# Cross-attention on one core: heads in pairs on two row tiles of TensorE

## The chip, the cores and the metric

The kernel runs on one core of a Trainium2 chip. The metric is the device time of one execution in microseconds (us); less is better. In the profile PE is TensorE's matmuls, PEld its weight loads (which overlap matmuls), DVE is VectorE, ACT is ScalarE, POOL is GpSimd and SP is SyncE, which only issues DMA transfers; SPq and POOLq are the DMA queues of SyncE and GpSimd. L432 is line 432 of the kernel.

## The reference

Thirty-two batches; each has 56 query rows of 128 features and a context of 1500 rows of 128 features. 16 heads of 8 features.

```python
k = split_heads(ctx @ Wk + bk)
v = split_heads(ctx @ Wv + bv)
q = split_heads(layernorm(x) @ Wq + bq)
scores = einsum('bhqd,bhkd->bhqk', q, k) / sqrt(8)
attn = softmax(scores, axis=-1)
x = x + merge_heads(einsum('bhqk,bhkd->bhqd', attn, v)) @ Wo + bo
# feed-forward: one expert takes every row (gates are constant)
x = x + relu(layernorm(x) @ W1[1] + b1[1]) @ W2[1] + b2[1]
```

All is in float32. Most time goes into the attention, batch after batch; the feed-forward comes once, at the end.

## The kernel before

Keys and queries are each split into a high and a low part of type F32R, so that a product of three terms (high x high, high x low, low x high) has nearly the precision of float32 in one matmul. The 16 heads stand in four groups of four heads, 32 feature rows a group. For each group `k_pack` holds three terms of 32 rows and 32 rows of ones under them; `q_mx` holds the queries of a group spread out by head (`q_diag`, block-diagonal, made on GpSimd with a mask), `q_pack` the same with the negated maxima in the last 32 rows, so that the score matmul subtracts the row maximum.

The 1500 keys are 12 tiles of 125. A step of the loop (`step(b)`) does batch b's scores, exponentials and attention, and in the same step for later batches: transposes of the context and key projections of batch b+2, value projections and maxima of batch b+1. The step has four slots of three key tiles; the order on TensorE is written out by hand (`MX_PLACES`, `MX_COUNTS`, `T_AT`, `K_AT`, `V_AT`):

- `score` (L455): 24 halves of a key tile a step, each two matmuls of 128 rows x 125 key columns as weights and 224 columns streamed, alternating between two PSUM banks. Half n waits for the exponential n-2.
- `score_max` (L432): 24 maxima matmuls a step (pair of heads x third of the keys), 96 rows, 500 columns streamed, over three PSUM banks; VectorE's `reduce_max` (L793) empties each.
- `attend` (L470): probabilities times values, in blocks of three key tiles, on four 32-column tiles of the array.
- `transpose_ctx` (L401), `project_k` (L410), `project_v` (L420) in thirds; ScalarE stores the transposed context, the high part of the keys (L645) and the values (L631); VectorE the low part of the keys (L816).
- `turn_sums`, `spread_inverse` (L479, L487): the softmax sums of batch b-1.
- `shift_rows` (L440): the maxima, split into three bf16 terms on VectorE (`split_shift`, L799 to L811), are turned into rows; VectorE (L835) and ScalarE (L668) copy them into `q_pack`.

ScalarE does the exponentials (L622), 24 a step, half a key tile each. SyncE loads contexts (L234) and issues 24 key-pack transfers a step (L251). GpSimd makes `q_diag` (L318), issues 12 query-pack transfers (L332) and copies `q_pack` (L313). Ahead of the steps it fills the ones of `k_pack` (L297).

Of the kernel before, what the change touches and what calls it, by code (L numbers as in the profile page):

```python
# [28 lines left out]
def xattn_ffn_kernel(nc, x, ctx, Wk, bk, Wv, bv, Wq, bq, Wo, bo, W1, b1, W2, b2, out):  # L43
# [15 lines left out]
    HALF = 2 * GC  # L59
    MX = PAIRS * UN  # L60
# [12 lines left out]
    ST = 3  # L73
    SLOTS = KT // ST
    SU = 2 * ST
    LAST = SLOTS - 1
    RING = 2 * ST
    EARLY, LATE = 0, 1
    T_AT = {(0, EARLY): (0, 1), (0, LATE): (2,)}
    K_AT = {(1, EARLY): (0,), (1, LATE): (1,), (2, EARLY): (2,)}  # L80
    V_AT = {(2, LATE): (0,), (LAST, EARLY): (1,), (LAST, LATE): (2,)}


    MX_PLACES = (1, "sums", "attend", 2, 3, "early", 4, 5, "late")
    MX_COUNTS = ((0, 0, 0, 1, 1, 1, 1, 1, 1), (1, 0, 1, 1, 1, 0, 1, 1, 1), (1, 0, 1, 1, 1, 1, 1, 1, 0),
                 (1, 1, 1, 1, 0, 0, 0, 0, 0))
    MX_FIRST = [sum(sum(c) for c in MX_COUNTS[:s]) for s in range(SLOTS + 1)]
    assert MX_FIRST[-1] == MX
    K_LO_AT = {(1, 5): 0, (2, 0): 1, (2, 5): 2}
    O_AT = {0: 0, 1: 1, 2: 2}  # L90
    PARTS = ((0, 2), (2, UN))

    with ExitStack() as es:
# [8 lines left out]
        ctx_t = sb("ctx_t", [D, 2, SK])  # L102
        k_hi = sb("k_hi", [D, SK], F32R)
# [4 lines left out]
        q_diag = sb("q_diag", [D, 2, HG, SQ], F32R)  # L108
        q_mx = sb("q_mx", [3 * R, 2, G, GC], F32R)
        q_pack = sb("q_pack", [128, 2, G, GC], F32R)  # L110
# [4 lines left out]
        mx = sb("mx", [PC, PAIRS, UN])  # L115
        neg_max = sb("neg_max", [PC, PAIRS])
        rest1 = sb("rest1", [PC, PAIRS])
        rest2 = sb("rest2", [PC, PAIRS])
        shift = sb("shift", [PC, PAIRS, R], BF16)
# [16 lines left out]
        mask_parts = sb("mask_parts", [128, HG, G])  # L136
        head_mask = sb("head_mask", [128, HG])
# [3 lines left out]
        wk_sb, wv_sb, wq_sb, wo_sb = (sb(n, [D, D]) for n in ("wk_sb", "wv_sb", "wq_sb", "wo_sb"))  # L141
# [7 lines left out]
        S_BANK = (0, 1)  # L149
        X_BANK = (2, 3, 4)  # L150
        O_BANK = 5
        A_BANK, B_BANK = 6, 7
        T_UNIT, K_UNIT, V_UNIT = (A_BANK, B_BANK, A_BANK), (B_BANK, A_BANK, B_BANK), 3 * (A_BANK,)

        OUT_BANK = X_BANK[1:] + (A_BANK, B_BANK)
        HID_BANK = (S_BANK, (X_BANK[0], O_BANK))
# [4 lines left out]
        ident_cast, mask_made, k_ones_made = sem("ident_cast"), sem("mask_made"), sem("k_ones_made")  # L161
# [7 lines left out]
        ctx_transposed, ctxt_stored = sem("ctx_transposed"), sem("ctxt_stored")  # L169
        k_projected, k_hi_stored, k_lo_stored = sem("k_projected"), sem("k_hi_stored"), sem("k_lo_stored")  # L170
        gate = sem("gate")
        q_diag_made, q_copied, k_pack_ready = sem("q_diag_made"), sem("q_copied"), sem("k_pack_ready")
        q_packed = [sem(f"q_packed{g}") for g in range(G)]
        k_packed = [[sem(f"k_packed{part}_{g}") for g in range(G)] for part in range(len(PARTS))]
        v_projected, v_stored = sem("v_projected"), sem("v_stored")
        max_scored, max_reduced = sem("max_scored"), sem("max_reduced")
        shift_step, shift_split = sem("shift_step"), sem("shift_split")
        shift_rowed, shift_stored = sem("shift_rowed"), [sem("shift_stored0"), sem("shift_stored1")]
        scored, exped, av_done = sem("scored"), sem("exped"), sem("av_done")
        acc_stored, sums_turned, sums_inverted, inverse_spread, attn_picked, attn_stored = (  # L180
            sem(n) for n in ("acc_stored", "sums_turned", "sums_inverted", "inverse_spread", "attn_picked", "attn_stored"))
# [4 lines left out]
        N_QK, N_W = 4, 9  # L186
        PACKS = 3
# [6 lines left out]
        row = lambda v: v.rearrange("(o n) -> o n", o=1)  # L194

        def inside(b, d=0):

            return not isinstance(b.n, int) or 0 <= b.n + d < B

        def shift_copy(b1_, half):  # L200

            return (q_pack[3 * R:128, b1_.par, 2 * half:2 * half + 2],
                    ps[3 * R:128, X_BANK[half], 0:HALF].rearrange("p (g c) -> p g c", g=2))

        def steps(eng, step, last=2, after_first=lambda: None):

            step(Batch(-1, 0))
            after_first()
            for n in (-1, 0, 1):
                step(Batch(n // 2, n % 2))  # L210
            with eng.Fori(1, (B - last) // 2) as k:
                step(Batch(k, 0))
                step(Batch(k, 1))
            for n in range(B - last, B):
                step(Batch(n // 2, n % 2))

        block = es.enter_context(nc.Block())

        @block.sync
        def _(sp):  # L220
            sp.dma_start(x_sb[:], x_dram).then_inc(x_loaded, 16)
            for dst, src in ((wq_sb, Wq), (bq_sb, col(bq)), (wk_sb, Wk), (bk_sb, col(bk))):
                sp.dma_start(dst[:], src).then_inc(qk_loaded, 16)
# [9 lines left out]
            def load_ctx(b):  # L233
                sp.dma_start(ctx_rows[:, b.par], ctx_dram[b.n]).then_inc(ctx_loaded[b.par], 16)  # L234

            def step(b):
# [4 lines left out]
                if not inside(b, 2):  # L241
                    return
# [664 lines left out]
```

## Time and profile before

| what | value |
|---|---|
| time, median of 3 runs | 860.12 us (859.45 to 861.3) |
| profiled execution, span from its first to its last instruction | 858.9 us (it has no other time of its own on record; the median of the runs is 1.2 us above it) |
| PE matmul busy | 828.9 us, 97% |
| PE weight loads busy | 685.2 us, 80% |
| VectorE busy | 682.5 us, 79% |
| ScalarE busy | 553.9 us, 64% |
| GpSimd busy | 267.3 us, 31% |
| mean granted TensorE clock, share of full speed | 0.992 |
| chain that ended last, share of TensorE | 94% |

Busy times count an instruction from its start to its modelled end. Matmuls are pipelined, so several can be in flight; the cost of a piece is read from the distance of starts.

### The profile page before, as it was taken

The numbers are of one execution on the slowest core, as the hardware profiler recorded it, in microseconds if no ns is written. First come the engines' busy times: TensorE is split into PE (matmuls) and PEld (weight loads), VectorE is DVE, ScalarE is ACT, GpSimd is POOL, SyncE is SP. The second block draws the span as 40 slices with busy tenths as digits, with TensorE's granted clock in tenths as the row PEclk, the third lists the DMA queues.
The fourth block names the chain that finished last, engine by engine and source line by source line (L and its number), as shares of the span: only waits on it lengthen the run. The fifth ranks groups of instructions, "written<-read, shape, count | busy, mean of one in ns | idle before, by whom it ended". The sixth has DMA issues, their size and how long they took to land.

```text
span 858.9 us, 29928 instructions
## 1 busy us (share of the span) xinstructions
PE 828.9 (97%) x10448; PEld 685.2 (80%) x10448; DVE 682.5 (79%) x1354; ACT 553.9 (64%) x1116; POOL 267.3 (31%) x506
## 2 busy tenths in 40 slices
PE   2889999999999999999999999999999999999998
PEld 1467888888888888888888888888888888888876
DVE  6677888787888888788888888888887878888855
ACT  1536666666766676767666767666667676766663
POOL 6632223333322233333222333332233333222000
PEclk9989999999999999999999999999999999999999
DMA  4565555455555544655555456555554555554101
GB/s 139 140 173 124 144 139 139 130 151 139 144 136 140 139 129 131 153 140 142 136 141 135 131 134 151 140 141 136 143 133 129 141 146 142 140 137 109 37 3 44
DMA packets 58719, 112.11 MB, mean 131 GB/s; under 512 B 19490, under 2 KB 42404, under 8 KB 58692
## 3 DMA queue, kind: packets, MB, share of 16 engines
q1 hardware_dynamic: 46404, 100.72, 45.7%
q0 software_dynamic: 12288, 11.03, 5.2%
q8 instruction: 17, 0.28, 0.1%
q14 instruction: 10, 0.08, 0.0%
HBM read 26.02 MB, written 0.92 MB: 31 GB/s over the span
## 4 chain that ended last, share of the span: by engine, by line
PE 94%; DVE 3%; DMA 1%; ACT 1%; issue 0%; POOL 0%; SPq 0%; POOLq 0%; ACTq 0%
PE ps L432 23%; PE ps L455 20%; PE ps L470 19%; PE ps L420 10%; PE ps L410 9%; PE ps L401 5%; PE ps L440 2%; PE ps L487 2%; DMA k_pack<-k_lo 1%; PE ps L479 1%; DVE mx L793 1%; PE ps L567 1%; PE ps L575 1%; DVE ident_bf L746 1%; PE ps L361 1%
## 5 line engine op out<-in xcount | busy, mean ns | idle before, releaser
L793 DVE TENSOR_REDUCE mx<-ps 112x1 f32<-112x500 f32 x768 | 475.0, 670 | 50.3 <-PE ps L432 44.4
L622 ACT ACTIVATE probs<-ps 125x448 f32<-125x448 f32 x768 | 378.8, 550 | 194.8 <-PE ps L455 193.9
L432 PE MATMUL ps<-k_pack,q_mx 96*112 96x500 f32 x768 | 357.5, 467 | 3.8 <-DVE mx L793 2.4
L455 PEld LDWEIGHTS ps<-q_pack,k_pack 128*125 128x125 f32 x1536 | 265.1, 189 | 47.7 <-ACT probs L622 24.4
L455 PE MATMUL ps<-q_pack,k_pack 128*125 128x224 f32 x1536 | 287.0, 279 | 1.7 <-ACT probs L622 1.7
L332 POOL DMA_DIRECT2D q_mx<-q_diag x384 | 189.8, 502 | 30.0 <-POOL q_diag L318 22.4
L313 POOL CAST q_pack<-q_mx 96x896 fp32r<-96x896 f32 x32 | 29.7, 927 | 490.8 <-PE ps L455 480.4
L432 PEld LDWEIGHTS ps<-k_pack,q_mx 96*112 96x112 f32 x768 | 136.3, 178 | 53.3 <-DVE mx L793 31.0
L470 PE MATMUL ps<-probs,v_ext 125*32 125x112 f32 (+1 forms) x6144 | 173.7, 261 | 0.0
L470 PEld LDWEIGHTS ps<-probs,v_ext 125*32 125x32 f32 (+1 forms) x6144 | 141.3, 104 | 26.6 <-issue 22.4
L420 PE MATMUL ps<-wv_sb,ctx_t 128*125 128x128 f32 x768 | 103.1, 277 | 0.0
L410 PE MATMUL ps<-ctx_t,wk_sb 128*128 128x500 f32 x192 | 97.2, 589 | 0.7 <-DVE k_lo L816 0.7
L420 PEld LDWEIGHTS ps<-wv_sb,ctx_t 128*125 128x125 f32 x768 | 91.5, 188 | 3.0
L645 ACT ACTIVATE k_hi<-ps,bk_sb 128x500 fp32r<-128x500 f32 x96 | 65.3, 680 | 38.1 <-PE ps L410 38.1
L816 DVE SCALAR_TENSOR_TENSOR k_lo<-ps,bk_sb,k_hi 128x500 fp32r<-128x500 f32 x96 | 70.5, 735 | 24.3 <-ACT k_hi L645 22.3
L631 ACT COPY v_ext<-ps 125x512 f32<-125x512 f32 x96 | 56.4, 587 | 27.9 <-PE ps L420 26.4
L637 ACT COPY ctx_t<-ps 128x500 f32<-128x500 f32 x96 | 53.4, 587 | 9.2 <-PE ps L401 5.7
L401 PE MATMUL ps<-ident,ctx_rows 125*128 125x125 f32 x384 | 54.8, 282 | 0.0
L401 PEld LDWEIGHTS ps<-ident,ctx_rows 125*128 125x128 f32 x384 | 46.6, 148 | 3.9 <-issue 1.5
L773 DVE COPY acc_sb<-ps 128x224 f32<-128x224 f32 x32 | 12.5, 392 | 41.8 <-PE ps L470 41.8
L410 PEld LDWEIGHTS ps<-ctx_t,wk_sb 128*128 128x128 f32 x192 | 32.1, 193 | 3.6 <-DVE k_lo L816 1.5
L835 DVE CAST q_pack<-ps 32x448 fp32r<-32x448 f32 x32 | 20.1, 629 | 16.7 <-PE ps L440 16.7
(81 smaller groups left out, 363.1 us busy)
## 6 DMA issues: line engine op xcount, KB each, us to landing
k_pack<-k_hi SPq DMA_DIRECT2D x256, 125.0 KB, 2.3
ctx_rows<-in_ctx_dram SPq DMA_DIRECT2D x32, 750.0 KB
k_pack<-k_lo SPq DMA_DIRECT2D x128, 125.0 KB, 2.3
k_pack<-k_hi SPq DMA_DIRECT2D x256, 62.5 KB, 2.0
q_mx<-q_diag POOLq DMA_DIRECT2D x384, 28.0 KB, 1.9
k_pack<-k_lo SPq DMA_DIRECT2D x128, 62.5 KB, 2.0
x_sb<-in_x_dram SPq DMA_DIRECT2D x1, 896.0 KB, 5.4
out_dram<-xn SPq DMA_DIRECT2D x3, 256.0 KB, 2.3
```

Of the source, the lines that this page charges most:

```text
L332: pool.dma_start(q_mx[R * term:R * term + R, b2_.par, g].bitcast(F32), q_diag[R * g:R * g + R, part].rearrange("p i q -> p (i q)").bitcast ...
L401: last = nc.tensor.transpose(ps[:, bank, KP * s:KP * s + KP], ctx_rows[:, b2_.par, UT * u + s], ident[0:KP, 0:KP])
L410: mm(ps[:, K_UNIT[u], 0:UC], wk_sb[:], ctx_t[:, b2_.par, UC * u:UC * u + UC], start=True, stop=True).then_inc(k_projected, 1)
L420: last = mm(ps[0:KP, V_UNIT[u], D * s:D * s + D], ctx_t[:, b1_.par, KP * t:KP * t + KP], wv_sb[:], start=True, stop=True)
L432: mm(ps[0:PC, X_BANK[n % len(X_BANK)], 0:UC], q_mx[:, b1_.par, p // 2, PC * (p % 2):PC * (p % 2) + PC], k_pack[0:3 * R, b1_.par, p // 2, U ...
L455: last = mm(ps[0:KP, S_BANK[half], GC * g:GC * g + GC], k_pack[:, b.par, 2 * half + g, KP * t:KP * t + KP], q_pack[:, b.par, 2 * half + g] ...
L470: last = mm(ps[R * j:R * j + hi - lo, O_BANK, PC * i:PC * i + PC], v_ext[:, b.par, t, j, lo:hi], probs[0:KP, 2 * (t % RING) + j // 2, GC * ...
L622: nc.scalar.activation(probs[0:KP, 2 * (t % RING) + half], ps[0:KP, S_BANK[half], 0:HALF], ACT.Exp, scale=SCALE).then_inc(exped, 1)
L631: copy(dst, src).then_inc(v_stored, 1)
L645: nc.scalar.activation(k_hi[:, UC * u:UC * u + UC], ps[:, K_UNIT[u], 0:UC], ACT.Identity, bias=bk_sb[:]).then_inc(k_hi_stored, 1)
L793: vec.tensor_reduce(mx[:, n % PAIRS, n // PAIRS:n // PAIRS + 1], ps[0:PC, X_BANK[n % len(X_BANK)], 0:UC], AX.X, ALU.max).then_inc(max_redu ...
L816: vec.scalar_tensor_tensor(k_lo[:, cols], ps[:, K_UNIT[u], 0:UC], bk_sb[:], k_hi[:, cols].bitcast(F32), ALU.add, ALU.subtract).then_inc(k_ ...
```

## The change

Scores and maxima go from one group of four heads on 128 or 96 rows to two heads on 64 rows, on two row tiles of the array (rows 0 to 63 and 64 to 127). The feature rows are put into another order for it by rearranging `Wq`, `Wk` and their biases at the start. Of the 64 rows 16 are ones, and three times 16 hold the three terms. `q_diag` is now filled by 12 small transfers straight from the queries (no mask, no `q_mx`), and `q_pack` is made by a matmul with the identity over `q_diag` onto which the shift is accumulated (`add_shift`), stored by ScalarE in one copy.

The step has 12 score slots of a whole key tile. Maxima come two matmuls a slot, three slots ahead (the last three slots work for batch b+2). All PSUM work beside scores and attention takes turns over four banks (`P_BANK`): each use has a place in an order of 36 a step (`X_AT`, `AT`), waits until the use four places before it is emptied, and has one semaphore a bank for filled and for emptied. Scores have three banks instead of two. ScalarE stores the whole keys (`k_full`), GpSimd splits them into high and low part, and SyncE packs them in thirds, six transfers each. `split_shift` stands at the start of a step's last group.

```diff
+    S_BANK = (0, 1, 2)
+    P_BANK = (3, 4, 5, 6)
+    X_AT = (0, 2, 5, 8, 10, 14, 17, 19, 24, 27, 29, 33)
+    AT = {"t0": 4, "k0": 7, "t1": 12, "sum": 13, "k1": 16, "t2": 21, "v0": 22, "inv": 23, "k2": 26,
+          "v1": 31, "q": 32, "v2": 35}
...
+            def pack_keys(bp, u):
+                sp.wait_ge(k_split, 2 * (UN * bp.n + u + 1))
...
+                    sp.wait_ge(scored, 2 * KT * (bp.n - 2) + 2 * UT * (u + 1))
...
+                for j in range(J):
+                    for term, k in enumerate((k_hi, k_hi, k_lo)):
+                        lo = RT * j + TERM * (1 + term)
+                        sp.dma_start(k_pack[lo:lo + TERM, bp.par, :, cols].bitcast(F32),
+                                     k[RT * j:RT * j + RT, cols].bitcast(F32)).then_inc(k_packed[u], 16)
...
             for par in range(2):
-                nc.gpsimd.memset(k_pack[3 * R:128, par].bitcast(F32), 1.0).then_inc(k_ones_made, 1)
+                for j in range(J):
+                    nc.gpsimd.memset(k_pack[RT * j:RT * j + TERM, par].bitcast(F32), 1.0).then_inc(k_ones_made, 1)
...
+            def pack_queries(b, b2_):
+                if inside(b):
+                    pool.wait_ge(filled[AT["q"] % NP], earlier(b.plus(-1), AT["q"]) + 1)
+                for j in range(J):
+                    for a in range(2):
+                        for term, q in enumerate((q_hi, q_lo, q_hi)):
+                            lo = RT * j + TERM * (1 + term) + DH * a
+                            pool.dma_start(
+                                q_diag[lo:lo + DH, b2_.par, :, SQ * a:SQ * a + SQ].bitcast(F32),
...
+            def split_keys(b, b2_, u):
+                pool.wait_ge(emptied[AT[K_JOB[u]] % NP], earlier(b, AT[K_JOB[u]]) + 1)
...
+                nc.gpsimd.tensor_copy(k_hi[:, cols], k_full[:, cols]).then_inc(k_split, 1)
+                nc.gpsimd.tensor_tensor(k_lo[:, cols], k_full[:, cols], k_hi[:, cols].bitcast(F32),
+                                        ALU.subtract).then_inc(k_split, 1)
...
+            def score_max(b, s):
+                bx, n = maxima_of(b, s)
+                c, g = n // G, n % G
...
+                for j in range(J):
+                    bank = free_bank(b, at + j)
+                    mm(ps[0:PC, bank, 0:UC], q_diag[RT * j:RT * j + RT, bx.par, g],
+                       k_pack[RT * j:RT * j + RT, bx.par, g, UC * c:UC * c + UC],
+                       start=True, stop=True).then_inc(filled[(at + j) % NP], 1)
...
+            def add_shift(b, b1_):
+                bank = free_bank(b, at)
+                mm(ps[:, bank, 0:HALF], ident_r[:], q_diag[:, b1_.par].rearrange("p g c -> p (g c)"),
+                   start=True, stop=False, skip_group_check=True)
+                pe.wait_ge(shift_split, b1_.n + 1)
+                for g in range(G):
+                    last = mm(ps[:, bank, PC * g:PC * g + PC], shift[:, g].rearrange("p j r -> p (j r)"),
+                              ident_bf[0:PC, 0:PC], start=False, stop=(g == G - 1), skip_group_check=True)
...
-            def score(b, n):
...
+            def score(b, t):
...
+                if t or inside(b, -1):
+                    pe.wait_ge(exped, 2 * KT * b.n + 2 * t - 1)
+                for g in range(G):
+                    for j in range(J):
+                        last = mm(ps[0:KP, S_BANK[(2 * t + j) % 3], PC * g:PC * g + PC],
+                                  k_pack[RT * j:RT * j + RT, b.par, g, KP * t:KP * t + KP],
+                                  q_pack[RT * j:RT * j + RT, b.par, g], start=True, stop=True)
+                        if g == G - 1:
+                            last.then_inc(scored, 1)
...
+                def score_slot(s):
+                    if inside(b):
+                        score(b, s)
+                    if has_maxima(b, s):
+                        score_max(b, s)
...
+                for group in range(GROUPS):
+                    score_slot(ST * group)
+                    score_slot(ST * group + 1)
+                    if group < UN and inside(b, 2):
+                        transpose_ctx(b, b2_, group)
+                    if group == 1 and inside(b, -1):
...
+                        turn_sums(bank, filled[AT["sum"] % NP])
+                    if group >= 2 and inside(b, 1):
+                        project_v(b, b1_, group - 2)
+                    if group == 2 and inside(b, -1):
...
+                        spread_inverse(bank, filled[AT["inv"] % NP])
+                    if group == GROUPS - 1 and inside(b, 1):
+                        add_shift(b, b1_)
+                    if group == 0 and inside(b, -1):
+                        attend(bm, GROUPS - 1)
+                    if group and inside(b):
+                        attend(b, group - 1)
+                    score_slot(ST * group + 2)
+                    if group < UN and inside(b, 2):
+                        project_k(b, b2_, group)
+                    if group == GROUPS - 1 and inside(b, 1):
+                        project_v(b, b1_, 2)
...
+                    if inside(b):
+                        for n in range(4):
+                            exponent(b, 2 * ST * group + n)
...
+                    if inside(b):
+                        for n in (4, 5):
+                            exponent(b, 2 * ST * group + n)
...
+                for group in range(GROUPS):
+                    if group == GROUPS - 1:
+                        before_maxima()
+                        if inside(b, 1):
+                            split_shift(b, b1_)
+                    maxima(ST * group)
+                    maxima(ST * group + 1)
```

The last part of the diff is VectorE's order; the part ahead of it is ScalarE's, where the stores of the group's transposes and values stand between the two lots of exponentials and the store of its keys behind the second.

## Rows read from the trace of the kernel before

**Rows 1.** The page, parts 1 and 4: span, busy time by engine, the last chain.

```profile
span 858.9 us, 29928 instructions
...
PE 828.9 (97%) x10448; PEld 685.2 (80%) x10448; DVE 682.5 (79%) x1354; ACT 553.9 (64%) x1116; POOL 267.3 (31%) x506
...
PE 94%; DVE 3%; DMA 1%; ACT 1%; issue 0%; POOL 0%; SPq 0%; POOLq 0%; ACTq 0%
```

**Rows 2.** Line L835 alone: count, durations in ns, first and last start (us).

```profile
L835 DVE CAST q_pack<-ps x32: 629/629/631, 53.3 to 816.4; 32x448 fp32r<-32x448 f32 x32
```

**Rows 3.** TensorE in order of time around an attend block: start us, busy us.

```profile
407.27 0.39 PE L432 MATMUL ps<-k_pack,q_mx 96*112 96x500 f32 x1
407.59 1.36 PE L470 MATMUL ps<-probs,v_ext 125*32 125x112 f32 x48
408.88 0.49 PE L432 MATMUL ps<-k_pack,q_mx 96*112 96x500 f32 x1
409.20 0.38 PE L455 MATMUL ps<-q_pack,k_pack 128*125 128x224 f32 x2
409.42 0.40 PE L432 MATMUL ps<-k_pack,q_mx 96*112 96x500 f32 x1
409.65 0.38 PE L455 MATMUL ps<-q_pack,k_pack 128*125 128x224 f32 x2
```

**Rows 4.** TensorE in order of time around a key projection.

```profile
411.38 0.38 PE L455 MATMUL ps<-q_pack,k_pack 128*125 128x224 f32 x2
411.59 1.01 PE L410 MATMUL ps<-ctx_t,wk_sb 128*128 128x500 f32 x2
...
412.67 0.39 PE L455 MATMUL ps<-q_pack,k_pack 128*125 128x224 f32 x2
```

**Rows 5.** Groups by line and shape: busy us, mean ns | idle before, releasers.

```profile
L622 ACT ACTIVATE probs<-ps 125x448 f32<-125x448 f32 x768 | 378.8, 550 | 194.8 <-PE ps L455 193.9
L455 PEld LDWEIGHTS ps<-q_pack,k_pack 128*125 128x125 f32 x1536 | 265.1, 189 | 47.7 <-ACT probs L622 24.4 <-issue 1.3
L332 POOL DMA_DIRECT2D q_mx<-q_diag x384 | 189.8, 502 | 30.0 <-POOL q_diag L318 22.4 <-issue 7.4
...
L432 PEld LDWEIGHTS ps<-k_pack,q_mx 96*112 96x112 f32 x768 | 136.3, 178 | 53.3 <-DVE mx L793 31.0 <-issue 21.2 <-DVE rows_all L766 0.7
...
L440 PE MATMUL ps<-ident_bf,shift 112*32 112x112 bf16 x256 | 18.1, 214 | 2.2 <-DVE shift L811 2.2
L318 POOL TENSOR_TENSOR q_diag<-q_hi,head_mask 128x224 fp32r<-128x224 f32 x32 | 17.7, 554 | 6.2 <-DVE q_lo L756 6.2
...
L479 PEld LDWEIGHTS ps<-sum_sel,acc_sb 128*112 128x112 f32 x128 | 17.4, 177 | 1.2 <-DVE attn L788 0.8
...
L297 POOL MEMSET k_pack<- 32x6000 f32 x2 | 10.2, 5135 | 0.1
```

**Rows 6.** Order of time, all engines: handovers between TensorE, ScalarE and VectorE.

```profile
409.40 1.26 DVE L793 TENSOR_REDUCE mx<-ps 112x1 f32<-112x500 f32 x2 [0.74 <-PE ps L432]
...
409.69 0.98 ACT L622 ACTIVATE probs<-ps 125x448 f32<-125x448 f32 x2 [1.49 <-PE ps L455]
...
422.52 0.98 ACT L622 ACTIVATE probs<-ps 125x448 f32<-125x448 f32 x2 [2.03 <-PE ps L455]
422.95 0.18 DVE L799 TENSOR_REDUCE neg_max<-mx 112x8 f32<-112x24 f32 x1
...
423.26 0.77 PE L455 MATMUL ps<-q_pack,k_pack 128*125 128x224 f32 x4
...
424.10 0.18 DVE L811 CAST shift<-rest 112x8 bf16<-112x8 f32 x1
```

**Rows 7.** Order of time in the prologue: the first maxima matmuls.

```profile
33.19 1.07 PE L432 MATMUL ps<-k_pack,q_mx 96*112 96x500 f32 x3 [0.52 <-DVE rows_all L766]
```

**Rows 8.** SyncE's queue in order of time, and the page's DMA issues (KB each, median us to landing).

```profile
442.65 1.22 SPq L251 DMA_DIRECT2D k_pack<-k_hi  x2
...
k_pack<-k_hi SPq DMA_DIRECT2D x256, 125.0 KB, 2.3
```

More of the change, by code:

```diff
@@ L194, in xattn_ffn_kernel, with steps @@
         row = lambda v: v.rearrange("(o n) -> o n", o=1)
+        turned_bias = lambda v: v.rearrange("(g e d o) -> e d g o", g=G, e=4, o=1)
         def inside(b, d=0):
             return not isinstance(b.n, int) or 0 <= b.n + d < B
[L200 to L208, printed above, removed]
+        def steps(eng, step, last=2, before_maxima=lambda: None):
+            step(Batch(-1, 0), before_maxima)
             for n in (-1, 0, 1):
@@ L344, in _, with step @@
+            def step(b, before_maxima=lambda: None):
+                b2_ = b.plus(2)
+                if inside(b, 2):
+                    pack_queries(b, b2_)
+                    for u in range(UN):
+                        split_keys(b, b2_, u)
+                before_maxima()
+            steps(pool, step, before_maxima=lambda: pool.wait_ge(q_lo_stored, NQ))
         @block.tensor
@@ L464, in attend @@
+            def attend(b, group):
+                pe.wait_ge(exped, 2 * KT * b.n + 2 * ST * (group + 1))
+                if group == 0:
+                    for job in (V_JOB[0], V_JOB[2]):
+                        pe.wait_ge(emptied[AT[job] % NP], earlier(b.plus(-1), AT[job]) + 1)
                     if inside(b, -1):
                         pe.wait_ge(acc_stored, b.n)
[L466 to L472 removed]
@@ L473, in attend @@
-                last.then_inc(av_done, 1)
-            def turn_sums(bm):
-                pe.wait_ge(acc_stored, bm.n + 1)
+                for t in range(ST * group, ST * group + ST):
+                    for i in (1, 0):
+                        lo, hi = PAIR_COLS[i]
+                        for g in range(G):
+                            last = mm(ps[R * g:R * g + hi - lo, O_BANK, PC * i:PC * i + PC],
+                                      v_ext[:, b.par, t, g, lo:hi],
+                                      probs[0:KP, 2 * (t % RING) + i, PC * g:PC * g + PC],
+                                      start=(t == 0 and i == 1), stop=(t == KT - 1), skip_group_check=True)
+                    last.then_inc(av_done, 1)
@@ L543, in _ @@
+            pe.wait_ge(weights_turned, 2)
             pe.wait_ge(qk_loaded, 16 * N_QK)
             queries(0, 1)
-            steps(pe, step, after_first=rest)
-            end = Batch((B - 1) // 2, (B - 1) % 2)
-            for t in range(KT - ST, KT):
-                attend(end, t)
+            pe.wait_ge(k_ones_made, 2 * J)
+            steps(pe, step, before_maxima=rest)
+            attend(Batch((B - 1) // 2, (B - 1) % 2), GROUPS - 1)
             pe.wait_ge(attn_stored, B - 1)
@@ L682, in _ @@
             act.wait_ge(acc_zeroed, 1)
-            steps(act, step, after_first=rest)
+            steps(act, step, before_maxima=rest)
             act.wait_ge(w_loaded, 16 * N_W)
```

614 lines of the change are left out of this document (272 added, 342 removed).

## The prediction

> **What bounds the kernel now.** I read the page first, its chain of waits second, then TensorE's instructions in order of time through one step, and last the latencies between engines. The page gives TensorE 97% of the span and the chain that ended last 94% on it [rows 1]: the reader is to see that a step is as long as TensorE's program. A step is 24.61 us: the 32 copies of L835, one per step, run from 53.3 to 816.4 us [rows 2]. The order of time shows what each piece costs, from one start to the next [rows 3, 4]. A score block of half a key tile (two matmuls, called S below) takes 0.22 us (409.20 to 409.42), a maxima matmul (M) 0.23 (409.42 to 409.65). The attend block lies between two M; 407.27 to 409.20 is 1.93 us, and less two M (0.46) it is 1.47. The M ahead of it and the M behind it take 0.32 instead of 0.23, so going into and out of its 32-column tiles costs about 0.1 us each time. A key projection is 1.29 (411.38 to 412.67) less one S and one M, 0.85. The unhindered costs of S, M and attend add up to 24 x 0.22 + 24 x 0.23 + 4 x 1.47 = 16.7 of the 24.6 us, and the change touches the first two.
>
> What limits S is the weight load: two of its matmuls stand 0.11 us apart, and a load of 125 columns is the longest of its group; loads go by columns, not by rows (96 rows x 112 columns 178 ns, 128 rows x 112 columns 177, 128 x 125 columns 189) [rows 5]. Between the blocks VectorE and ScalarE have air: two maxima reductions take 1.26 us, two exponentials 0.98 [rows 6], so of each slot (one key tile, 24.61 / 12 = 2.05 us) they fill well under it.
>
> **The change, part by part, per step.** The terms are differences against 24.61 us.
>
> *Maxima.* 24 matmuls become 24 on two row tiles, 64 rows each, in pairs. No row of the trace shows two row tiles at once. Bounds: a pair runs side by side (0.23) or one behind the other (0.46). The nearest row is the attend block, whose four column tiles run side by side: its 48 matmuls of 112 columns start within 1.29 us, 27 ns apart [rows 3], against 0.05 at the least (0.22 / 2 x 112 / 224) if each had to stream alone. I take side by side: 12 x 0.23 = 2.76 against 5.52, -2.76.
>
> *Scores.* 48 matmuls of 224 columns become 96 of 112, each with its own load of 125 columns. Halving the rows makes no load shorter [rows 5], and it takes twice as many. Bounds for a key tile (8 matmuls): two row tiles loading side by side, 4 x 0.108 = 0.43; one load behind the other, 8 x 0.108 = 0.86. Before it was 2 x 0.22 = 0.44. I take 0.43 by the same neighbour: 12 x 0.43 against 5.28, -0.12. So the scores gain nothing, although the array streams half as long.
>
> *Switches of tiling.* Scores and maxima now use another tiling than the context transposes and the key and value projections. Each group of three slots goes from row tiles to whole rows ahead of the transposes (in the last group ahead of a value projection), and to whole rows and back around the last projection: three more switches. The attend block's two were there before. At 0.1 us each as at the attend block [rows 3], 4 x 3 x 0.1 = +1.2; bounds 0 and 0.2 each. The Trainium skill ("TensorEngine Tiling (Array Packing)", Tiling Modes, Key Properties) says that a change of tiling mode drains TensorE, though moving to another tile of the same mode does not. The trace agrees with 0.1 us at each end of the attend block, and by the rule this term stands rather than falls to 0.
>
> *The new wait.* Before, halves alternated, and a projection, a transposition or the attend block lay between. Now the whole of slot t+1's score waits for the first exponential of slot t (`exped >= 2t-1`, three score banks), and between the first and second slot of each group lies only one pair of maxima. The loop: the last matmul for the first bank starts 3 x 0.108 = 0.32 after the slot's first; a matmul of 112 columns is 0.21 to its end [rows 5]; ScalarE starts 0.11 after that (the pair of 409.20 ends at 409.58, the exponential starts at 409.69) [rows 3, 6]; it takes 0.55 [rows 5]; TensorE goes on 0.15 later. That last figure: four score matmuls unheld are busy 0.38 + 0.22 = 0.60; those of 423.26 took 0.77, so the third was 0.17 late, at 423.65, and the exponential that it waited for ended at 423.50 [rows 6]. Behind the waiting score stands TensorE's whole program, and VectorE waits for the maxima in it. Sum 0.32 + 0.21 + 0.11 + 0.55 + 0.15 = 1.34. TensorE fills 0.43 + 0.23 = 0.66 of it: 0.68 idle, four times a step, +2.72. The loop from the second slot to the third is covered by transposes and attend (over 1.9), and from the third to the next group by a projection (0.43 + 0.23 + 0.1 + 0.85 + 0.1 = 1.71 against 1.34).
>
> *Last group.* Its first value projection takes the bank that this group's first maxima filled, and VectorE reduces those only after `split_shift`, which now stands first in the group. The pair of slot 8 starts 0.23 + 1.05 = 1.28 ahead of the group; VectorE starts 0.52 after a maxima matmul (408.88 to 409.40) [rows 3, 6] and takes 0.63 each, so it is done 0.50 into the group; the split chain takes 1.33 (422.95 to 424.28) [rows 6], the next reduction 0.63: 2.5, and with 0.1 for the two handovers 2.6. TensorE is there at 1.34 + 0.66 + 0.1 = 2.1: +0.5. Bounds 0 and 1.0. The query block (one 448-column matmul and four small ones) replaces the shift rows: even.
>
> *At nothing.* VectorE loses three key corrections and a copy per step; it was not the bound. GpSimd takes the split: two operations of 500 columns, at no more than 2.5 ns a column (554 / 224 [rows 5]) 2.5 us a third. The cover: the first third is projected at the end of the first group, a quarter of a step of 26.2 or 6.6 us into it, split at 9.1, packed by six transfers (two issues take 1.22, and 2.3 to landing [rows 8]: 6 us) at 15, and wanted by the maxima of slot 9, three quarters in, at 19.6. Ahead of the split in GpSimd's order stand 12 query transfers (0.5 each, 6 us [rows 5]) that start 3 us before the step; ahead in SyncE's queue the last third of the previous batch and the context load, both gone by 7 us. Without that cover of 4 us each further us would be one a step.
>
> *Prologue.* The ones in the key pack are four fills instead of two, of 6000 elements each, 5.1 us [rows 5]: GpSimd is free at 26 instead of 15 us, then issues 6 us of query transfers and 2.5 us of split, and six packs land 6 us later: first maxima near 40 us instead of 33.19 [rows 7]. VectorE's backlog ahead of the first score is about as long, so +6 once.
>
> *Sum.* -2.76 - 0.12 + 1.2 + 2.72 + 0.5 = +1.54 us a step; 31 steps, +48; with the prologue +54. The profiled span of 858.9 becomes 913, and with the 1.2 us by which the median of the runs stands above that span, 914.
>
> **The rivals.** *Loads cost half (faster).* If a load into 64 rows took half as long, a slot's score would be 0.22: the loop shrinks by 0.16 and the two other slots of a group by 0.21 each, 2.3 us a step: -0.8 x 31 + 6 = -19, so 841. It decides from the point where the net 1.74 us a step (the 1.54 and the prologue's 6 / 31) is paid: 1.74 / 4 = 0.43 of the 1.18 us of score work in a group's loop and slots, so below 0.27 us a slot. For it: that is what half an array suggests. Against it: loads of 96 and of 128 rows are equally long [rows 5]. The Trainium skill ("TensorEngine Tiling (Array Packing)", Overview, Theoretical Speedup) gives up to 2x for contractions of at most 64 rows; by that rule scores would come out as in this rival. No row here shows it.
>
> *Loads don't overlap (much slower).* The change then does not do what it says for the scores: 0.86 a slot, the loop grows by 0.33 and the other two slots by 0.43, 4.8 a step: 914 + 148 = 1062. If the streams don't overlap either, 0.23 more in two slots of three, 1.8 a step, gives about 1120. For it: the loads of two row tiles are 125 columns each, and no row shows two at once. Against it: the attend block's tiles run side by side.
>
> *No wait, or free switches.* If switches cost nothing, 914 - 37 = 877; at 0.2 each, 951. Without the last group's wait 898, with twice that wait 930. None alone reaches 860.
>
> **How the numbers follow.** The forecast, row tiles side by side with the gaps, has 0.62, and its own range is 877 to 951; loads at half price 0.18 (about 841); an end within 0.2% of before, between these two, 0.04; loads that queue 0.16. Less than 0.2% cannot be told from no change on this kernel. The predicted time is 914. The range from 836 to 970 leaves out the queueing loads and 0.04 at the low end. Faster 0.18, same 0.04, slower 0.62 + 0.16 = 0.78.
>
> **What would show it.** Steps of 26.2 us; score matmuls in blocks of eight, 0.43 us long; in the list of waits, TensorE on the exponentials for about 4 x 0.68 x 31 = 84 us, always at the second slot of a group; VectorE's share down to about two thirds; first maxima near 40 us. The prediction is wrong if score blocks take under 0.27 or over 0.5 us, if the second slot starts less than 1.1 us after the first, or if TensorE waits for VectorE's banks or for key packs instead.

## The result and the profile after

The changed kernel takes 1143.88 us (median of 4 runs, 1138.58 to 1151.62) against 859.93 for the kernel before beside it: ratio 1.3306, 95% interval 1.3274 to 1.3337. The forecast was 914 (836 to 970): the sign is right, the size is not.

The page of the changed kernel: span, busy time by engine, the last chain, one group by line, two DMA issues (KB each, median us to landing). Compare [rows 1, 8].

```profile
span 1143.2 us, 31777 instructions
...
PE 912.3 (80%) x11888; PEld 672.9 (59%) x11888; DVE 644.5 (56%) x1228; ACT 565.8 (49%) x1116; POOL 412.8 (36%) x602
...
PE 44%; DMA 30%; SPq 8%; POOL 6%; issue 4%; ACT 4%; DVE 3%; POOLq 0%; ACTq 0%; DVEq 0%
...
L429 PE MATMUL ps<-k_pack,q_diag 64*112 64x500 f32 x768 | 192.9, 484 | 146.5 <-DMA k_pack<-k_lo 132.3
...
k_pack<-k_hi SPq DMA_DIRECT2D x384, 125.0 KB, 4.8
...
k_pack<-k_lo SPq DMA_DIRECT2D x192, 125.0 KB, 5.9
```

TensorE fell from 94% to 44% of the last chain, and DMA rose from 1% to 30%. The key packs of 125 KB land in 4.8 and 5.9 us; those of 125 KB before landed in 2.3. The copy of `q_pack` (once a step, as L835 in [rows 2]) gives the length of a step:

```profile
L651 ACT CAST q_pack<-ps x32: 532/532/539, 83.8 to 1094.2; 128x448 fp32r<-128x448 f32 x32
```

(1094.2 - 83.8) / 31 = 32.59 us instead of 24.61: 31 x 7.98 = 247 of the 284 us that the span grew; 37 lie outside the steps. TensorE's waits (us in total, times, longest):

```profile
PE ps L429 <- DMA k_pack<-k_lo: 132.3, 29, 5.3
PE ps L451 <- ACT probs L619: 45.1, 101, 0.6
```

The first line is one wait in nearly every step (27 of the 29 fall into the 31 steps, 129.5 us). It is seen in TensorE's order of time (start, busy time, in brackets the idle time ahead and what ended it; compare [rows 3, 4]); slot 0 of this step is the score of 506.18, slot 9 that of 525.67:

```profile
506.18 0.65 PE L451 MATMUL ps<-q_pack,k_pack 64*125 64x112 f32 x8
506.66 0.43 PE L429 MATMUL ps<-k_pack,q_diag 64*112 64x500 f32 x2
507.53 0.64 PE L451 MATMUL ps<-q_pack,k_pack 64*125 64x112 f32 x8 [0.44 <-ACT probs L619]
...
525.67 0.65 PE L451 MATMUL ps<-q_pack,k_pack 64*125 64x112 f32 x8
531.12 0.84 PE L429 MATMUL ps<-k_pack,q_diag 64*112 64x500 f32 x2 [4.81 <-DMA k_pack<-k_lo]
531.68 1.00 PE L451 MATMUL ps<-q_pack,k_pack 64*125 64x112 f32 x8
```

The maxima of slot 9 are the first to want the first third of batch b+2's keys. The chain that ended last shows how that third came there:

```profile
512.34 0.69 ACT k_full L645
...
513.94 1.26 POOL k_lo L341
...
515.44 0.55 SPq L259
...
518.60 12.48 DMA k_pack<-k_lo
...
531.12 0.84 PE ps L429 x2
```

From the last of the six issues to the landing 12.48 us pass. Ahead in the queue are six packs of the batch before and the context load (`ctx_rows`), behind it, from 521.63, six of the second third (SyncE in order of time):

```profile
508.18 0.60 SPq L259 DMA_DIRECT2D k_pack<-k_lo  x1
509.15 0.27 SPq L239 DMA_DIRECT2D ctx_rows<-in_ctx_dram  x1
515.44 1.18 SPq L259 DMA_DIRECT2D k_pack<-k_hi  x2
```

Four stretches (length, busy us of PE, PEld, DVE, ACT, POOL, granted clock, DMA share, GB/s):

```profile
499.70:505.10 5.40, 5.40 (x73) 4.51 (x71) 1.75 (x4) 1.79 (x5) 1.69 (x4) 0.65 0.01 2
...
518.00:526.00 8.00, 7.56 (x104) 5.35 (x104) 4.92 (x9) 4.88 (x11) 1.86 (x2) 1.00 0.90 130
...
529.00:531.00 2.00, 0.00 (x0) 0.00 (x0) 0.00 (x0) 0.00 (x0) 0.00 (x0) 0.96 0.32 73
531.00:533.10 2.10, 1.98 (x12) 1.56 (x12) 1.18 (x2) 0.38 (x1) 0.00 (x0) 0.50 0.22 53
```

Two things are to be seen. While packs run, the DMA engines are 0.90 busy and move 130 GB/s. And the wait costs twice: after 4.8 us without work TensorE goes on at the lower of its two clock levels (0.50, 1.2 instead of 2.4 GHz), and the stretch that follows the wait of the step before is granted 0.65. There the attend block takes 1.76 us from start to start instead of 1.29.

VectorE's split of the maxima, in the step's last group, beside GpSimd's split of the keys (all engines in order of time; compare the 0.18 us cast in [rows 6]):

```profile
526.73 0.60 POOL L339 CAST k_hi<-k_full 128x500 fp32r<-128x500 f32 x1 [5.32 <-ACT k_full L645]
526.77 0.60 DVE L818 CAST shift<-rest 112x8 bf16<-112x8 f32 x1
527.41 1.27 POOL L341 TENSOR_TENSOR k_lo<-k_full,k_hi 128x500 fp32r<-128x500 f32 x1
527.61 1.11 DVE L822 CAST shift<-rest 112x8 bf16<-112x8 f32 x1
```

Each of the two slow casts ends with the GpSimd operation beside it (527.37 and 527.33, 528.72 and 528.68). In the changed kernel this hides behind the wait for the packs.

### The profile page after: what moved, and what is told of

Same layout as the page of the kernel before. It is cut to its first block, busy times and chain, and to the rows that moved or that the text cites. A ratio compares the mean times of both kernels' runs of the same rounds, so it can differ in the third digit from the quotient of the medians.

```text
span 1143.2 us, 31777 instructions
## 1 busy us (share of the span) xinstructions
PE 912.3 (80%) x11888; PEld 672.9 (59%) x11888; DVE 644.5 (56%) x1228; ACT 565.8 (49%) x1116; POOL 412.8 (36%) x602
## 3 DMA queue, kind: packets, MB, share of 16 engines
HBM read 26.02 MB, written 0.92 MB: 24 GB/s over the span
## 4 chain that ended last, share of the span: by engine, by line
PE 44%; DMA 30%; SPq 8%; POOL 6%; issue 4%; ACT 4%; DVE 3%; POOLq 0%; ACTq 0%; DVEq 0%
DMA k_pack<-k_lo 30%; PE ps L451 10%; PE ps L468 9%; PE ps L415 9%; SPq L259 8%; PE ps L429 6%; PE ps L407 3%; POOL k_lo L341 3%; ACT probs L619 2%; PE ps L399 2%; POOL q_diag L328 2%; ACT k_full L645 2%; POOL k_hi L339 1%; PE ps L440 1%; DVE xn L736 1%
## 5 line engine op out<-in xcount | busy, mean ns | idle before, releaser
L451 PEld LDWEIGHTS ps<-q_pack,k_pack 64*125 64x125 f32 x3072 | 216.9, 195 | 171.2 <-ACT probs L619 143.4
L429 PE MATMUL ps<-k_pack,q_diag 64*112 64x500 f32 x768 | 192.9, 484 | 146.5 <-DMA k_pack<-k_lo 132.3
L451 PE MATMUL ps<-q_pack,k_pack 64*125 64x112 f32 x3072 | 259.6, 289 | 45.4 <-ACT probs L619 45.1
L328 POOL DMA_DIRECT2D q_diag<-q_hi x256 | 140.6, 550 | 254.3 <-PE ps L440 231.5
L339 POOL CAST k_hi<-k_full 128x500 fp32r<-128x500 f32 x96 | 57.8, 602 | 377.7 <-ACT k_full L645 377.5
L429 PEld LDWEIGHTS ps<-k_pack,q_diag 64*112 64x112 f32 x768 | 80.4, 193 | 158.0 <-DMA k_pack<-k_lo 136.1
L415 PE MATMUL ps<-wv_sb,ctx_t 128*125 128x128 f32 x768 | 136.0, 332 | 3.2 <-DVE mx L803 3.2
L341 POOL TENSOR_TENSOR k_lo<-k_full,k_hi 128x500 fp32r<-128x500 f32 x96 | 120.5, 1255 | 7.8
L645 ACT ACTIVATE k_full<-ps,bk_sb 128x500 f32<-128x500 f32 x96 | 65.0, 678 | 47.4 <-PE ps L407 47.4
L328 POOL DMA_DIRECT2D q_diag<-q_lo x128 | 70.0, 547 | 8.6
L399 PEld LDWEIGHTS ps<-ident,ctx_rows 125*128 125x128 f32 x384 | 41.9, 145 | 25.5 <-issue 24.8
```

What stands on the lines that cost most here:

```text
L328: pool.dma_start(q_diag[lo:lo + DH, b2_.par, :, SQ * a:SQ * a + SQ].bitcast(F32), q[RT * j + R * a:RT * j + R * a + R, bass.ds(b2_.n, 1), ...
L341: nc.gpsimd.tensor_tensor(k_lo[:, cols], k_full[:, cols], k_hi[:, cols].bitcast(F32), ALU.subtract).then_inc(k_split, 1)
L399: last = nc.tensor.transpose(ps[:, bank, KP * s:KP * s + KP], ctx_rows[:, b2_.par, UT * u + s], ident[0:KP, 0:KP])
L415: last = mm(ps[0:KP, bank, D * s:D * s + D], ctx_t[:, b1_.par, KP * t:KP * t + KP], wv_sb[:], start=True, stop=True)
L429: mm(ps[0:PC, bank, 0:UC], q_diag[RT * j:RT * j + RT, bx.par, g], k_pack[RT * j:RT * j + RT, bx.par, g, UC * c:UC * c + UC], start=True, s ...
L451: last = mm(ps[0:KP, S_BANK[(2 * t + j) % 3], PC * g:PC * g + PC], k_pack[RT * j:RT * j + RT, b.par, g, KP * t:KP * t + KP], q_pack[RT * j ...
```

## The experiments

Steps below are the distance from the first to the last `q_pack` copy over 31, as above. The kernel before took 859.4 to 860.9 beside each. Where no ratio is given, the time is that of one run.

### Why the packs are late

**e1: packs into 32 partitions.**

```diff
+                        to = k_pack[lo:lo + TERM, bp.par, :, cols]
+                        if inside(bp, -2):
+                            lo, g = RT * j + (32, 32, 0)[term], (0, 2, 0)[term]
+                            to = k_pack[lo:lo + 32, bp.par, g:g + 2, cols]
```

> After the first two batches every key pack is written into 32 partitions x 2 groups instead of 16 x 4: same bytes, same 2000-byte runs, same number of transfers and waits (the packed keys are then not the right ones). Theory A, the narrow destination makes the packs slow: landing falls from 4.8 to 5.9 us to under 3.5, TensorE's wait for the first third (4.9 us a step) goes, the clock stays up, 910 to 940 us. Theory B, the context load in front of them in the queue is what they wait for: landing stays over 4 us for those behind it, 1050 to 1140. Theory C, runs of 2000 instead of 4000 bytes are the cost: no change, 1140.

Measured: 981.01, step 27.39; packs land in 3.6 and 3.7 us, and TensorE's wait for them is 3.2 us in all. So the number of partitions that a pack writes matters. The wait goes as theory A said, but the time is 41 us over its range, and the packs still land later than the 2.3 us before.

**e2: the context load in two parts, 112 and 13 partitions.**

```diff
-                sp.dma_start(ctx_rows[:, b.par], ctx_dram[b.n]).then_inc(ctx_loaded[b.par], 16)
+                for lo, hi in ((0, 112), (112, KP)):
+                    sp.dma_start(ctx_rows[lo:hi, b.par], ctx_dram[b.n, lo:hi]).then_inc(ctx_loaded[b.par], 16)
```

> The context load of a batch is issued as two transfers, 112 and 13 partitions, instead of one of 125. Theory B: alone, the load keeps the DMA engines only about a third busy, so it sits on a few of them and the packs behind it wait on those; spread over all it is gone in 2 to 3 us and the first third lands in time, 910 to 950 us. Theory A alone or C: the packs stay as slow as they are, TensorE still waits, 1100 to 1140.

Measured: 973.76 (ratio 1.132, 1.1277 to 1.1362), step 27.39, wait for packs 1.0 us in all, though they still land in 4.5 and 5.0 us. Splitting the context load alone saves 170 us; the time is still 24 us over theory B's range.

**e3: the context load behind the first third's packs.**

```diff
+                if inside(b, 2):
+                    pack_keys(b2_, 0)
...
-                    pack_keys(b2_, 0)
```

> The context load is issued behind the first third's packs instead of ahead of them. Theory B: the first third lands in time, but now the second third stands behind the load and is wanted three slots later, so a part of the wait comes back there: 960 to 1100 us. Theory A or C: 1120 to 1140, the wait stays at the first third.

Measured: 1181.07, step 34.06, over every range that was expected. The wait does not go, it moves to the second third's packs, at slot 1 of the next step (TensorE's waits):

```profile
PE ps L430 <- DMA k_pack<-k_lo: 138.0, 31, 11.0
```

**e4: packs of 25 instead of 500 columns.**

```diff
+                if inside(bp, -2):
+                    cols = slice(UC * u, UC * u + 25)
```

> After the first two batches each key pack moves only 25 of its 500 columns (the keys in the pack are then mostly stale); issues, waits and all engine work stay. All theories of slow packs: TensorE waits for no pack, and the sum of the prediction without that wait is tested: steps of 26.2 us, 914 us. If the row tiles, the switches or the gap after the first slot cost more than was forecast, over 950.

Measured: 976.54, step 27.15; these packs land in 1.8 us and nothing waits for them. So even packs that cost next to nothing leave 62 us above the forecast: there is a second cause. It is in TensorE's and VectorE's order of time in the last group:

```profile
517.12 1.14 PE L417 MATMUL ps<-wv_sb,ctx_t 128*125 128x128 f32 x8 [1.42 <-DVE mx L805]
```

```profile
514.54 0.60 DVE L820 CAST shift<-rest 112x8 bf16<-112x8 f32 x1
...
515.38 1.12 DVE L824 CAST shift<-rest 112x8 bf16<-112x8 f32 x1
516.40 2.42 DVE L805 TENSOR_REDUCE mx<-ps 112x1 f32<-112x500 f32 x4
```

The slow casts hold up the reductions, the reductions a bank, the bank the value projection. This is one of the steps with the longer wait; over all steps it is 26.4 us in 30 waits.

**e8: the kernel before with e2's context load.** The same two-part edit on the other kernel.

> The kernel before with the two-part context load. In it no wait for a pack stands on TensorE's path, so both theories of slow packs expect no change: 858 to 861 us. If spreading the load helped by itself, it would show here as some us less.

Measured: 859.62 beside 859.38. There the one-part load costs nothing; what e2 saves belongs to the change.

### What is left without the packs' wait

All of these carry e2's context load.

**e7: GpSimd holds the last third's split until VectorE's split is done.**

```diff
+                    if u == 2:
+                        pool.wait_ge(shift_split, b2_.n)
```

> The two-part context load, and GpSimd splits the last third of the keys only after VectorE's split of the maxima is done. Theory, the two small conversions of that chain (0.39 and 0.66 us on average instead of 0.19) are held back by the GpSimd operation beside them: they fall to 0.19, the wait for a bank ahead of the value projection of the last group shrinks by 0.8 to 1.4 us a step, 930 to 950 us. Rival, they are slow for another reason: no change, 970 to 976.

Measured: 942.75, 31 us less than e2, step 26.41. The third cast of the chain takes 0.18 us again (VectorE's order of time):

```profile
519.95 0.18 DVE L825 CAST shift<-rest 112x8 bf16<-112x8 f32 x1
```

**e6: the packs' ones by two fills over all partitions instead of four over 16.**

```diff
-                for j in range(J):
-                    nc.gpsimd.memset(k_pack[RT * j:RT * j + TERM, par].bitcast(F32), 1.0).then_inc(k_ones_made, 1)
+                nc.gpsimd.memset(k_pack[:, par].bitcast(F32), 1.0).then_inc(k_ones_made, 1)
```

> The two-part context load, and the ones of the key pack are filled by two fills over all 128 partitions instead of four over 16 (6000 elements a partition each). Theory, the fills on GpSimd hold back the normalisation on VectorE, which ran 12.8 us beside them: 10 us of filling less let TensorE's first work start 8 to 10 us earlier, 963 to 966 us against 973.8. Rival, the start is bound by the loads or by the query transfers: 971 to 974.

Measured: 957.55, 16 us less than e2 and 5 below what was expected; 9 us of it lie ahead of the first `q_pack` copy (66.4 us instead of 75.6), the rest in the steps (27.17 instead of 27.39). The first maxima come at 40.76 us instead of 49.64. VectorE's normalisation of the queries takes 3.68 us; beside the four fills it took 12.74.

**e5: transposes and a value projection between a group's first two slots**, with the order of the banks (`X_AT`, `AT`) to match.

```diff
-                    score_slot(ST * group + 1)
                     if group < UN and inside(b, 2):
                         transpose_ctx(b, b2_, group)
+                    if group == GROUPS - 1 and inside(b, 1):
+                        project_v(b, b1_, 1)
+                    score_slot(ST * group + 1)
```

> The two-part context load of e2, and TensorE's order changed: each group's transposes (in the last group its first value projection) go between the group's first and second slot instead of behind the second, with their places in the bank order. Theory, the wait for the first exponential is idle time that other work can fill: the steps lose three times about 0.6 us and the last group's wait for a bank moves to the query block, 27.9 to about 25.4 us, 890 to 910 us. Rival, TensorE is busy there all the same (a drain or loads that the row tiles need) and the work only moves: 960 to 975.

Measured: 969.74, a miss; step 27.32. The first groups get shorter, but the slow casts now hold up a pair of maxima, and the attend block behind it runs at the low clock (granted 0.50, 2.47 us busy instead of 1.36).

**e9: e5, e6 and e7 together**, and `add_shift` behind the last group's attend block.

> All repairs together on the changed kernel: context rows loaded as 112 and 13 partitions, the packs' ones filled over 128 partitions at once, the last third's GpSimd split held until the two short casts of the batch's shift are done, the transposes one slot earlier and the first value projection put between the two score slots, and the shift of the queries' block added after the attend block of the last group. Theory (the change lost its time in the key packs' cover, in GpSimd slowing VectorE's short casts, and in the idle TensorE spots that lower the clock; the score block itself is no faster and no slower than before): a step of 24.9 to 25.3 us, of which TensorE's own work is nearly all, and a prologue 5 to 8 us longer than before: 875 to 895, slower than before all the same, because the mode switches (64-row and 128-row work in turn) take back what the narrower maxima gain. Rival (the change is good once its waits are gone): below 860. Rival (the wait of the second slot for the exponentials simply moves): 930 to 945, as when only the split was held.

Measured: 902.01 (ratio 1.0509, 1.0461 to 1.0557), 7 above what I expected, step 25.41; some 0.35 us a step is TensorE waiting for a store of ScalarE.

**e10: e9 with another order on ScalarE.**

```diff
-                        for n in range(4):
+                        for n in (0, 1):
                             exponent(b, 2 * ST * group + n)
...
+                    if inside(b):
+                        for n in (2, 3):
+                            exponent(b, 2 * ST * group + n)
```

> The kernel with all repairs, and ScalarE's order in a group changed: two exponentials, the store of the context's transposes (in the last group the store of a value projection), two exponentials, the other stores, two exponentials; in the other order four exponentials come first. Theory (TensorE's fillers between the slots wait for ScalarE's stores, or the stores delay the last exponentials): about 10 us less than the kernel with all repairs, 870 to 885. Rival (ScalarE's order is of no matter, TensorE sets the step): within 3 us of it.

Measured: 886.72 (ratio 1.0304, 1.0271 to 1.0336), 2 above the theory's range, step 24.90. In the step from 505.97 to 530.93 TensorE has no wait at all (a stretch of its order of time):

```profile
507.26 0.65 PE L453 MATMUL ps<-q_pack,k_pack 64*125 64x112 f32 x8
507.74 0.43 PE L431 MATMUL ps<-k_pack,q_diag 64*112 64x500 f32 x2
508.11 1.10 PE L409 MATMUL ps<-ctx_t,wk_sb 128*128 128x500 f32 x2
509.14 0.65 PE L453 MATMUL ps<-q_pack,k_pack 64*125 64x112 f32 x8
```

With every gap closed, a step still takes 0.3 us more than before. Its pieces, from start to start: a score block 0.48, a pair of maxima 0.37, a key projection 1.03.

### Two row tiles and the change of tiling

**e11: the score loop turned, first the four matmuls of one row tile, then the four of the other** (on e7).

```diff
-                for g in range(G):
-                    for j in range(J):
+                for j in range(J):
+                    for g in range(G):
```

> The kernel with the two-part context load and the held split (942.75), with the score loop turned: the four matmuls of one head on one 64-row tile, then the four of the other, where the changed kernel alternates between the two row tiles. Nothing else differs. Theory (two row tiles overlap only if matmuls for them follow each other): the score block goes from 0.43 to about 0.86 us, six blocks a step, 2.5 to 3.4 us a step over 31 steps: 1020 to 1045. Rival (loads by their 125 columns set the block anyway, so that order is of no matter): 940 to 946.

Measured: 941.99, as e7. A block still takes 0.48 us to the pair behind it (485.66 to 486.14):

```profile
485.66 0.65 PE L454 MATMUL ps<-q_pack,k_pack 64*125 64x112 f32 x8
486.14 0.44 PE L432 MATMUL ps<-k_pack,q_diag 64*112 64x500 f32 x2
```

My theory here was wrong: the two row tiles work side by side in either order. The single records show it: the eight loads start in pairs, 13 ns apart within a pair (3 ns in the changed kernel), and the pairs 0.107 us apart in both. So a 64-row load is not half as long; two of them run at once.

**e12 and e13: e10 with one small matmul more in each slot**, of 64 rows (the slot's own tiling) or of 128.

```diff
+                    if j == 0 and inside(b):
+                        mm(ps[0:PC, bank, 0:32], ident_r[0:64, 0:PC], ident_r[0:64, 0:32],
+                           start=True, stop=True, skip_group_check=True)
```

> The kernel with all repairs and the new order on ScalarE (886.72), and one small matmul more in each slot, between the score block and the pair of maxima: 64 rows by 112 columns of weights, 32 columns streamed, into the bank that the pair then overwrites. It stays in the tiling of its neighbours. Both theories: a load more on the path, 0.10 to 0.12 us a slot, 12 a step, 37 to 46 us: 923 to 933. It is the zero mark for the next kernel.

> As the kernel before it, but the small matmul has 128 rows, so that TensorE goes from row tiles to whole rows and back in each slot: 24 changes of tiling more a step and nothing else. Theory (the mis-sized term is the switch: about 0.15 us each way instead of the 0.10 read at the attend block, and ten round trips a step instead of six): 0.30 us a slot more than the 64-row twin, 3.6 a step, 110 to 120 us: 1035 to 1050. Forecast's price (0.1 each): 77 more, about 1005. Rival (a change of tiling costs nothing, and the step of 24.9 us comes from something else): the same as the twin, within 5 us.

Measured: 952.86 and 1121.55, both over all that was expected. One slot of each tells the price (TensorE's order of time, first e12, then e13):

```profile
502.45 0.64 PE L456 MATMUL ps<-q_pack,k_pack 64*125 64x112 f32 x8
502.93 0.22 PE L432 MATMUL ps<-ident_r 64*112 64x32 f32 x1
502.94 0.53 PE L434 MATMUL ps<-k_pack,q_diag 64*112 64x500 f32 x2
503.39 0.65 PE L401 MATMUL ps<-ident,ctx_rows 125*128 125x125 f32 x4
```

```profile
502.48 0.64 PE L456 MATMUL ps<-q_pack,k_pack 64*125 64x112 f32 x8
503.06 0.27 PE L432 MATMUL ps<-ident_r 128*112 128x32 f32 x1
503.26 0.48 PE L434 MATMUL ps<-k_pack,q_diag 64*112 64x500 f32 x2
503.67 1.14 PE L417 MATMUL ps<-wv_sb,ctx_t 128*125 128x128 f32 x8
```

From score block to the next piece it is 0.94 and 1.19 us: 0.25 for a round trip to whole rows and back. The usual step is 26.0 us in e12 (25 of 31) and 28.94 in e13 (16 of 31): (28.94 - 26.02) / 12 = 0.243, or 0.12 each way, between the forecast's 0.10 and my 0.15. The rest of both times is not this price: some steps, 4 of 31 in e12 and 10 in e13, are 6 to 19 us longer. The last section comes back to them.

## Why the prediction was wrong, step by step

**The step that failed** is "At nothing", its cover for the key packs. Its times held up to the issue: the first third's projection is done 5.9 us into the step (forecast 6.6), its split at 9.0 (9.1), and it is wanted at 20.0 (19.6). But the six packs, which I had land by 15, landed at 24.9 (531.08 less 506.18). Two terms failed. I carried the landing time of [rows 8] over, 2.3 us for a pack of 125 KB, though the change turns these packs from 32 partitions to 16. And I had the context load ahead of them in the queue gone by 7 us, with no row for it: in the trace its first packet starts at 512.18 and its last at 523.30, 17 us into the step. No rival of the prediction carried late packs; only its last sign of being wrong, TensorE waiting for key packs, named what came. The price for lost cover, "each further us would be one a step", was low too, because of the clock behind the wait: from e2 to the changed kernel a step grows by 5.2 us, with 4.2 of wait for packs in it (129.5 / 31).

The lateness has two causes that only together do harm. Packs into 16 partitions are slow: the trace's packets of 2000 bytes took 206 ns in the mean, 167 into 32 partitions (e1), where the packs land in 3.6 us instead of 4.8. This agrees with the Trainium skill ("SBUF — State Buffer", Door 1: The DMA port swizzle), by which a transfer's bandwidth hangs on how many of the 16 ports its partitions reach; by its table 16 partitions in a row reach four and 32 eight. A pack of 125 KB was also 32 packets of 4000 bytes before (284 ns each) and is 64 of 2000 now, in e1 too; what this adds no run shows, but without the narrow writes it does not make TensorE wait.

And the context load is long on few engines: while it runs alone the DMA share is 0.30.

```profile
513.80:515.40 1.60, 1.60 (x26) 1.34 (x26) 1.48 (x3) 1.23 (x4) 1.31 (x2) 1.00 0.30 123
```

The Trainium skill ("DMA: Bandwidth & Descriptors", Why a DMA increments its semaphore by 16 and not by 1, How many engines (k)) takes the largest number up to 16 that divides the outer dimension: 5 for 125 partitions. The trace agrees: 5 / 16 = 0.31.

On those engines both queue: the context packets take 448 ns in the mean, 263 before. Of the 384 packets of the first third 264 start by 521.9 and none from there to 522.8; the other 120, 0.31 of them, start later, with the context load nearly through. From 529 to 531, with TensorE waiting and the load over, the DMA share is 0.32 again. The records do not name a packet's engine, so that these are the same five is read from the counts. Either repair (e1, e2) removes the wait; a different order in the queue (e3) does not.

**The sum again**, in spans, with each repair's saving taken as it was measured:

| | us |
|---|---|
| span after | 1143.2 |
| packs late and the clock behind (to e2) | -171.7 |
| VectorE's split slowed by GpSimd (e2 to e7) | -30.6 |
| the fills of the prologue (e2 to e6) | -15.8 |
| left | 925.1 |
| forecast | 913 |

That the savings add up is assumed here; the first two were run in sequence, the third beside the second. Of the third row 6.7 us lie in the steps, chiefly e2's first six, and no run says why. The second row takes out also the 0.5 us a step that the forecast had for the last group; without it the forecast is 913 - 16 = 897, so that 28 us are left over. By the pieces of e10 below, block ends (0.5 a step) and the forecast's twelve switches at 0.12 instead of 0.10 (0.24) make 22 of them. So the change would have been slower without the late packs too.

**The last group** was mis-sized for the second row: I took 1.33 us for the split chain from the kernel before, where GpSimd was idle beside it. Here it took 2.6 in one step and 1.6 in the next (2.07 in the mean), and the value projection waited up to 1.4, 0.88 in the mean (e2: 26.3 us in 30 waits), instead of 0.5. What was missing is GpSimd's 1.9 us of split beside the chain.

**The prologue** was mis-sized for the third: +6 forecast, by GpSimd's time alone. First maxima come at 49.4 instead of 33.19 (forecast near 40), since the fills also slow VectorE's normalisation from 4.99 to 12.74 us; without that they come at 40.76 (e6).

**What held.** *Scores*: eight loads in 0.43 us, so no gain; the loads are what sets it, as these of the changed kernel show (TensorE's loads in order of time):

```profile
506.18 0.51 PEld L451 LDWEIGHTS ps<-q_pack,k_pack 64*125 64x125 f32 x8
506.61 0.18 PEld L429 LDWEIGHTS ps<-k_pack,q_diag 64*112 64x112 f32 x2
```

Eight loads start within the 0.43 us to the next block's; one behind the other at the 0.108 of the forecast they would need 0.86. The rivals "loads cost half" and "loads don't overlap" are both out (a pair of loads every 0.107 us, see e11), and e11 shows that the order of issue is no condition. *The new wait*: always at the second slot of a group, and its loop is 1.35 to 1.38 us against 1.34. The trace gives its idle time as 0.44 to 0.47 instead of 0.68, and as 45.1 us in all (58.3 in e2) instead of 84. That is another way of counting: the trace counts from the pair's modelled end, 0.43 after its start, the forecast from 0.23 after it. Less the forecast's 0.66 of work the loop of 1.35 leaves 0.69. *Switches*: 0.12 each, not 0.10 (e13).

**Whether the change could pay** without its waits is e10's answer. Scores and maxima unhindered were 10.8 of the 24.61 us, which leaves 13.81 for the rest. Now twelve blocks at 0.48 are 5.8, of which 0.05 each, up to the pair, I had not counted. Twelve pairs at 0.245 (0.365 less one switch, as each is followed by other work) are 2.9. Filling the gaps takes eight round trips to whole rows beside the attend blocks, and three changes more next to those: 19 x 0.12 = 2.3. The sum is 24.8, against 24.9 measured. The narrower maxima save 2.6 us; block ends (0.5) and switches (2.3) give it all back. The other 14 us of e10's span lie outside the steps. No kernel tried here beats the one before.

## What to carry to other kernels

A duration of a transfer holds for its partitions and for its neighbours in the DMA engines, so a cover of a few us needs both looked at: how many partitions the new transfer writes, and which other transfer is in flight then. When work moves to an idle engine, look at which short operations on another engine stand beside it now. A tiling with fewer rows has to pay for the road to it: count the round trips between the kinds of work, at both ends.

## What the hardware showed that was not expected

- A VectorE cast of 8 columns takes 0.18 us alone, but 0.60 and 1.11 beside GpSimd operations of 0.60 and 1.27 us, with which it ends.
- One wait of 4.8 us in a step of 33 leaves TensorE's granted clock at 0.50 to 0.65 for the stretch behind it; in e10, without such waits, the mean is 0.986.
- One more matmul and load in a slot (12257 matmuls in the trace instead of 11888) set off long steps. The page's queue of instruction loads goes from 19 packets to 55 and 109 (queue, packets, MB, share; first e10, then e12, then e13):

```profile
q8 instruction: 19, 0.31, 0.2%
```

```profile
q8 instruction: 55, 0.90, 0.5%
```

```profile
q8 instruction: 109, 1.79, 0.9%
```

In e10 these packets come from 57 to 162 and from 821 to 876 us alone, in e12 also around its long steps (from 325, 594, 706 and 771 on). In e13 the largest of TensorE's waits names no other engine, but "issue":

```profile
PE ps L456 <- issue: 42.5, 20, 3.1
```

That the program was loaded again in the middle of the loop is how I read this; no run tested it.
